# Adjacency mixer on eight cores: the loads of the adjacency read closed blocks of HBM

### What does this kernel compute?

```python
def _L0_gnn_ref(x, W, U, w_scale):           # W is adj, (8, 2048, 2048); x is (8, 2048, 64)
    Ws = 0.5 * (W + jnp.swapaxes(W, -1, -2))
    K = Ws * jax.nn.sigmoid(U @ U.T)[None, :, :]
    d = jax.lax.rsqrt(jnp.maximum(K.sum(axis=-1), 1e-12))
    K = K * d[:, :, None] * d[:, None, :]
    return w_scale * jnp.einsum('bnm,bmc->bnc', K, x)

def _L1_gnn_ref(X, adj, W, b, gamma, beta):  # three layers
    h = X
    for l in range(L):
        agg = jnp.einsum('bji,bjd->bid', adj, jnp.einsum('bnd,de->bne', h, W[l])) + b[l]
        h = jax.nn.relu(layer_norm(agg + h) * gamma[l] + beta[l])
    return h

h = jnp.maximum(_layernorm(x, axis=-1), 0.0)
x = x + _L0_gnn_ref(h, adj, U, w_scale)
h = jnp.maximum(_layernorm(x, axis=-1), 0.0)
x = x + _L1_gnn_ref(h, adj, W, b, gamma, beta)
```

### Which lines change?

The host now makes two flat arrays per core. `upper` holds, for each piece of the first stage in the order of its load, the [128, w] block of the adjacency and then that of its transpose, each with its 128 rows one behind the other; `lower` holds the blocks of the later loads in the same way. The kernel's loads take a closed block of 128 x w elements in place of 128 runs of w elements at a stride of 2048 elements. The tiles written in SBUF, the sizes, the number of transfers, their order and their waits stay.

```diff
+def upper_pieces(N):
+
+    T = N // P
+    return [(m, lo, hi) for m in range(T) for lo, hi in
+            (((m * P, N // 2), (N // 2, N)) if m < T // 2 else ((m * P, N),))]
+
+
+def lower_pieces(N):
+
+    T = N // P
+    return [(m, p * N // 2, min(m * P, (p + 1) * N // 2)) for p in range(2) for m in range(1 + p * T // 2, T)]
+
...
+            def rows_of(src, at, w):
+                return src[at:at + P * w].rearrange("(p w) -> p w", w=w)
+
+            UPPER = upper_pieces(N)
+            LOWER = lower_pieces(N)
+
             def load_row(m, q):
 
-                lo, hi = m * P, N
-                if m < SPLIT_ROWS:
-                    lo, hi = (lo, N // 2) if q == 0 else (N // 2, N)
-                sp.dma_start(Wt[:, m, lo:hi], adj[m * P:(m + 1) * P, lo:hi]).then_inc(w_in[m][q], 16)
+                i = [j for j, piece in enumerate(UPPER) if piece[0] == m][q]
+                lo, hi = UPPER[i][1:]
+                w, src = hi - lo, sum(2 * P * (b - a) for _, a, b in UPPER[:i])
+                sp.dma_start(Wt[:, m, lo:hi], rows_of(upper, src, w)).then_inc(w_in[m][q], 16)
                 at = row_at(m) - m * P
-                sp.dma_start(Kt[:, at + lo:at + hi], adj_t[m * P:(m + 1) * P, lo:hi]).then_inc(w_in[m][q], 16)
+                sp.dma_start(Kt[:, at + lo:at + hi], rows_of(upper, src + P * w, w)).then_inc(w_in[m][q], 16)
...
-                sp.dma_start(Wt[:, m, lo:hi], adj[m * P:(m + 1) * P, lo:hi]).then_inc(lower_in[m][p], 16)
+                src = sum(P * (b - a) for _, a, b in LOWER[:LOWER.index((m, lo, hi))])
+                sp.dma_start(Wt[:, m, lo:hi], rows_of(lower, src, hi - lo)).then_inc(lower_in[m][p], 16)
...
-    cores = [{"x": by_partition(x[b]), "adj": np.ascontiguousarray(adj[b]), "adj_t": np.ascontiguousarray(adj[b].T), **shared}
+    def piece_by_piece(arrays, pieces):
+
+        return np.concatenate([a[m * P:(m + 1) * P, lo:hi].reshape(-1) for m, lo, hi in pieces for a in arrays])
+
+    N = adj.shape[1]
+    cores = [{"x": by_partition(x[b]), "upper": piece_by_piece((adj[b], adj[b].T), upper_pieces(N)),
+              "lower": piece_by_piece((adj[b],), lower_pieces(N)), **shared}
              for b in range(CORES)]
```

More of the change, by code:

```diff
@@ L16, with adjacency_mixer @@
 LN_EPS = 1e-5
-def adjacency_mixer(nc, x, adj, adj_t, U, w_scale, W, bias, gamma, beta, out):
+U_RANK = 16
+def upper_pieces(N):
[5 more added lines that the diff above has]
+    return [(m, p * N // 2, min(m * P, (p + 1) * N // 2)) for p in range(2) for m in range(1 + p * T // 2, T)]
+def adjacency_mixer(nc, x, upper, lower, U, w_scale, W, bias, gamma, beta, out):
     fp32, bf16 = mybir.dt.float32, mybir.dt.bfloat16
@@ L23, in adjacency_mixer @@
     AX = mybir.AxisListType
-    N = adj.shape[0]
-    T = N // P
+    T = U.shape[1] // U_RANK
+    N = T * P
     C = x.shape[1] // T
-    R = U.shape[1] // T
+    R = U_RANK
     L = W.shape[1] // C
```

### What did one profiled run look like?

How to read it: one execution, slowest core, us unless ns; L and a number is a source line. 1 busy time by engine, 2 the same in 40 slices (tenths; PEclk the granted TensorE clock), 3 DMA queues, 4 the chain that set the end, 5 groups by cost and what they waited for, 6 DMA issues and landing times.

```text
span 203.8 us, 3047 instructions; the slowest of 8 cores (194.1 to 203.8 us)
## 1 busy us (share of the span) xinstructions
PE 160.0 (78%) x848; PEld 72.3 (35%) x848; DVE 101.3 (50%) x385; ACT 54.8 (27%) x137; POOL 46.2 (23%) x47
## 2 busy tenths in 40 slices
PE   0362227575498859999999999999999999999930
PEld 0330002212354334553553334343334344446620
DVE  2926381971776159863627203445403544505773
ACT  0573213243267635983111001111001011011000
POOL 2035310340524335235033000303000303000422
PEclk9999999579799979999999999999999999999996
DMA  4999999999899998299996000000000000000020
GB/s 97 163 284 219 232 252 233 177 245 209 250 153 216 312 339 274 67 281 301 371 344 253 2 0 0 0 3 0 0 0 0 0 3 2 0 0 3 0 77 26
DMA packets 12064, 27.46 MB, mean 135 GB/s; under 512 B 1808, under 2 KB 5136, under 8 KB 12048
## 3 DMA queue, kind: packets, MB, share of 16 engines
q1 hardware_dynamic: 12048, 27.27, 50.2%
HBM read 26.74 MB, written 0.52 MB: 134 GB/s over the span
## 4 chain that ended last, share of the span: by engine, by line
PE 60%; SPq 25%; DMA 9%; DVE 2%; issue 2%; POOLq 1%; ACT 0%; DVEq 0%; ACTq 0%
PE acc L384 38%; SPq L276 14%; SPq L274 10%; DMA k_upper<-adj_t 9%; PE acc L345 7%; PE turned L330 4%; PE gates L384 3%; PE turned L366 3%; PE acc L348 3%; PE gates L319 1%; PE turned L364 1%; POOLq L108 1%; DVE gates L622 0%; DVE k_upper L675 0%; DVE k_upper L579 0%
## 5 line engine op out<-in xcount | busy, mean ns | idle before, releaser
L384 PE MATMUL acc<-adjacency,k_upper 128*64 128x512 f32 (+1 forms) x384 | 77.2, 558 | 0.0
L384 PEld LDWEIGHTS acc<-adjacency,k_upper 128*64 128x64 f32 x384 | 27.8, 137 | 45.0 <-issue 42.7
L319 PE MATMUL gates<-u_right,u_left 128*128 128x512 bf16 (+3 forms) x40 | 16.9, 428 | 27.2 <-DVE k_upper L579 26.8
L569 DVE TENSOR_TENSOR k_upper<-k_upper,adjacency 128x512 f32<-128x512 f32 (+3 forms) x29 | 18.9, 650 | 26.8 <-DMA k_upper<-adj_t 26.8
L454 ACT ACTIVATE gates<-gates 128x512 f32<-128x512 f32 (+3 forms) x40 | 20.9, 524 | 32.3 <-PE gates L319 32.1
L547 POOL TENSOR_TENSOR rstd<-variance,minus_half 128x8 f32<-128x8 f32 (+1 forms) x7 | 12.1, 1730 | 75.4 <-DVE variance L615 71.2
L579 DVE SCALAR_TENSOR_TENSOR k_upper<-k_upper,gates 128x512 f32<-128x512 f32 (+3 forms) x40 | 23.6, 601 | 3.7 <-POOL k_upper L521 3.0
L675 DVE SCALAR_TENSOR_TENSOR k_upper<-turned,k_upper 128x64 f32<-128x64 f32 x48 | 7.5, 221 | 35.6 <-PE turned L366 35.5
L348 PE MATMUL acc<-k_upper,degree_h 128*64 128x512 f32 (+3 forms) x80 | 24.8, 620 | 0.0
L521 POOL TENSOR_TENSOR k_upper<-k_upper,adjacency 128x512 f32<-128x512 f32 x11 | 16.9, 1544 | 32.8 <-DMA k_upper<-adj_t 32.8
L461 ACT ACTIVATE adjacency<-turned 128x512 f32<-128x512 f32 (+3 forms) x36 | 18.7, 524 | 8.3 <-PE turned L330 7.8
(11 more groups left out here) (65 smaller groups left out, 121.6 us busy)
## 6 DMA issues: line engine op xcount, KB each, us to landing
adjacency<-adj SPq DMA_DIRECT2D x18, 512.0 KB, 12.1
k_upper<-adj_t SPq DMA_DIRECT2D x10, 512.0 KB, 20.3
adjacency<-adj SPq DMA_DIRECT2D x4, 448.0 KB, 12.1
adjacency<-adj SPq DMA_DIRECT2D x4, 384.0 KB, 13.1
adjacency<-adj SPq DMA_DIRECT2D x4, 320.0 KB, 12.7
adjacency<-adj SPq DMA_DIRECT2D x4, 256.0 KB, 11.3
k_upper<-adj_t SPq DMA_DIRECT2D x2, 448.0 KB, 17.2
k_upper<-adj_t SPq DMA_DIRECT2D x2, 384.0 KB, 18.3
```

Source lines behind the costliest of these rows:

```text
L319: nc.tensor.matmul(gates[:, u % GATES, 0:unit_cols(m, c)], ul[:, m * P:(m + 1) * P], ur[:, n0:n0 + unit_cols(m, c)], start=True, stop=True ...
L384: m = nc.tensor.matmul(acc_of(n)[a * C:(a + 1) * C, :], h[l][:, j * C:(j + 1) * C], Wt[:, j, c * CH + k0 * P:c * CH + k1 * P], start=(j == ...
L569: nc.vector.tensor_tensor(Kt[:, at:at + n], Kt[:, at:at + n], Wt[:, m, lo:lo + n], ALU.add).then_inc(summed, 1)
```

### How long did it take before?

| what | value |
|---|---|
| median of 3 runs | 207.08 us (205.81 to 207.21) |
| span of the profiled execution, slowest core (6) | 203.8 us |
| spans of the eight cores | 194.1 to 203.8 us |
| TensorE / VectorE / ScalarE / GpSimd busy | 160.0 / 101.3 / 54.8 / 46.2 us |
| read from HBM by that core | 26.74 MB |

### What was expected?

The prediction took the first stage to be bound by its loads' rate: a tenth more rate shrinks the 50 us from 10 to 60 by 4.5 us, and 207.1 - 4.5 gives about 202.6 us, range 195 to 209.

### Faster or slower?

The edit saved 9.6% of the run time.

The changed kernel takes 186.75 us (186.26 to 187.28, 4 runs) against 207.15 us before (4 runs): a ratio of 0.904, with a 95% interval of 0.900 to 0.908. The time forecast was 202.6 us, with a range of 195 to 209. The spans of the eight cores, 194.1 to 203.8 us before, are now 183.0 to 184.7 us.

A forecast was written before the change was run, and what follows sets the result against it.

The forecast's parts named there:

- the loads bound the first stage: First stage, slowest core: it waits for its loads, the last upper transfer landing at 71.98 us; VectorE waited 26.8 us.
- an earlier landing moves the end by as much: After the last upper landing: untouched TensorE work follows, so the end moves by the 4.5 us saved in loading.
- The direction, faster: Whole kernel: chance 0.56 for faster by over 1%, against 0.26 for within 1% and 0.18 for slower.
- the change acts through the rate alone: Loads: the change removes no byte, transfer or wait, and can act only through the rate at which loads come.
- the DMA engines were waiting for memory: First stage, two arrays read in turn: busy engines wait for memory, and an order memory likes better can raise the rate.
- if the rate rises by a tenth: Core 6's loads between 10 and 60 us: these 50 us shrink by 4.5 us, giving about 202.6 us.
- the best case of 197 us: All cores behave like core 0, with 17.0 us of waiting and a span of 194.1: 9.7 us less.
- a rate lower by a tenth: Loads between 10 and 60 us: the 50 us become 55.6 and the time 212 us.
- The rows read at a stride reached 353 GB/s: Later, lower loads at the same 8 KB stride: their rate meant nothing proved closed blocks the order memory likes better.
- The rival: First-stage loads: 16 engines walking one packed block meet in the same memory, 212 us; slower by over 1% had chance 0.18.

### Why was the prediction wrong?

**What the time came from.** The kernel before was slow in its first stage because its two arrays had rows 8,192 bytes apart and a size of 16 MiB each; together these held the loads to 226 to 289 GB/s per core between 10 and 60 us, and the closed blocks raised that to 317 to 320 GB/s on every core. The last upper transfer then lands at 53.65 us in place of 71.98, and the kernel takes 186.75 us in place of 207.15. That it takes both is shown by the strided layouts of the same loads: 8,192 bytes in arrays of 32 MiB 205.31 us (and in those of 16 MiB 205.2 to 205.6, the kernel before); 8,192 bytes in arrays of 17 MiB 191.55 us; 8,704 bytes in arrays of 32 MiB 190.45 us; 8,704 bytes in arrays of 17 MiB 188.16 us. Closed blocks take 186.20 us even in arrays filled up to 16 MiB with unread zeros, and 186.34 us without the filling, in two arrays. As a ratio to the kernel before they have an interval of 0.9035 to 0.9081 (with the filling), which lies below those of 191.55 us (0.9213 to 0.9386) and 190.45 us (0.9204 to 0.9331): closed blocks are better by some 2% than either half-cure.

**That the loads bound the first stage, and an earlier landing moves the end by as much: right.** The last landing on the chain of waits moved by 18.3 us and the span by 19.1 (203.8 to 184.7); the stretch behind the landing went from 131.8 to 131.1 us. VectorE's waiting for transfers fell from 26.8 us on the slowest core to 9.4. The direction, faster, was the one held likeliest; the time lies 8 us below the range of 195 to 209.

**That the change acts through the rate alone, and that the DMA engines were waiting for memory: right.** The 12,064 packets and their sizes are the same on both pages, and the engines' busy share between 10 and 60 us was 0.97 on core 6 at 227 GB/s and 1.00 at 320 GB/s. Only the addresses that they read had changed, so the busy time before held waiting that came from the layout.

**The size, "if the rate rises by a tenth", 4.5 us: this is the step that failed.** Over the 50 us from 10 to 60 the rate of core 6 rose by 320 / 227 = 1.41, not 1.1. The tenth was set between no gain and what the fastest core did (289 GB/s over the same 50 us), and the best case of 197 us took that core's whole behaviour as the ceiling. But that core lost by the same layout: with closed blocks it had 318 GB/s. The sum also counted 50 us, where the loads bound the stage until 71.98. With the measured rate the landing comes out, as an estimate from the traces: from 10 to 71.98 us core 6 had moved 14.4 MB at 232 GB/s, which at 320 GB/s take 44.9 us, 17.1 less; the first 10 us moved 1.8 MB in place of 1.3, worth another 1.5. That is 18.6 us, and 18.3 were measured.

A better ceiling stood in the profile before: 353 GB/s on core 6 from 100 to 110 us, with rows strided in the same way, but from one array. An estimate with it: the 50 us at 227 GB/s moved 11.4 MB, which at 353 GB/s take 32.2 us; 17.8 us less than 207.1 is 189.3 us. The 353 GB/s were named in the argument and left out of the sum. That 189.3 comes so near to 186.75 is partly luck, as the rate came out lower and the stretch was longer: with the 320 GB/s that were reached the same 50 us give 35.5 us and a time of 192.6.

Two smaller slips changed nothing. The prediction put core 6 at 211 to 242 GB/s between 10 and 60 us, and its stretches of 10 us had 211 to 252. And the time for a rate lower by a tenth is 207.1 + 5.6 = 212.7 us, not 212.

**"The rows read at a stride reached 353 GB/s", taken as a doubt about the gain: misread.** It showed that a stride of 8,192 bytes alone doesn't hold the rate down to 242 GB/s. It didn't show that two arrays read in turn at that stride cost nothing, and that was the case in the first stage. The profile before has the two side by side, two arrays in turn at 242 GB/s (10 to 20 us, core 6) and one array at 353, and that difference was the lead to follow. The stride isn't quite free even so: with closed blocks above and the lower loads put back to strided rows these loads ran at 277 to 325 GB/s between 80 and 90 us, against 308 to 336 as closed blocks. That cost no time, 186.17 us, as no engine waited for them.

**The rival, that packed blocks make the 16 engines meet in the same parts of memory, 212 us: it didn't happen.** The rate rose on all eight cores, from 226 to 289 GB/s to 317 to 320.

The Trainium skill, in "DMA: Bandwidth & Descriptors", section "Latency and other measured facts", has a row on HBM row pitches at large powers of two: with pitches from 512 KiB to 8 MiB copies ran at 207 down to 103 GB/s, where a padded pitch had 214, and it advises a padding of a few KiB or tiles laid out contiguously. The runs here agree with its direction at a far smaller pitch, 8 KiB (239 GB/s on core 6 in arrays of 32 MiB, 314 with each row 512 bytes longer), and with the second advice most clearly (317 to 320 GB/s on every core). They add that the pitch isn't the whole of it: with the pitch kept and the arrays 1 MiB longer the same core had 317, and the eight cores 302 to 317. The Trainium skill, in "HBM Reference", section "Specifications (TRN2)", puts the share of a core at about 358 GB/s when both cores of a pair stream. The 317 to 320 GB/s over 50 us and the 353 on core 6 lie under it; core 7 had 365 between 60 and 70 us before the change, and no run shows what the core that shares its memory did to that.

**What stays open.** Why size and pitch act together. It fits that transfers in flight at the same time meet in the same part of HBM when all their addresses differ by powers of two, but no run showed an address or a bank. Nor do the runs tell whether the meeting is between the two arrays of one core or between the two cores of a pair: the array size moved both. Why one core was hit less than the others (core 0 with 289 GB/s before, core 7 with 298 in arrays of 32 MiB) isn't known either. That a larger size shifted the arrays' places is itself taken from the allocator going by size. Nor is a power of two in the pitch enough by itself: of the 24 closed blocks that the first stage reads of the adjacency, and of the 24 of its transpose, 10 each have rows 4,096 bytes apart; with arrays filled to 16 MiB the rate was still 319 to 322 GB/s. There the rows follow each other without a gap. And one array of 32 MiB in which the blocks of a piece lie 1 MiB apart, at 8,192 bytes, took 199.02 us, with only the later part of the upper loads fast on core 6; a rule that gives this number isn't at hand.

### What carries over to other kernels?

Where loads bound a stage and the rate differs between stretches or cores at the same packet sizes and the same busy share, take the best rate in the trace as the ceiling for what a better layout may bring, not the rate of the luckiest core in the slow stage; here the ceiling was 353 GB/s and 320 came. Two large arrays with rows at a pitch like 8,192 bytes and sizes like 16 or 32 MiB, read in turn, are suspect: lay their tiles out closed in the order of the loads, or, where the layout can't be touched, make the arrays longer at their end; here 1 MiB of unread zeros behind each brought 13.7 of some 19 us. Before a gain from a new layout is put down to the layout, put back the arrays' old sizes as a control.

### What did the runs show of the hardware that wasn't expected?

- Unread zeros behind an array change the time: the kernel with the same strided loads at 8,192 bytes took 205.2 us in arrays of 16 MiB, 191.55 in arrays of 17 MiB and 205.31 in arrays of 32 MiB.
- A DMA busy share near 1 held at 227 GB/s (0.97) and at 320 GB/s (1.00).
- The slow layout hit the cores unequally, and the closed blocks made them alike: the spans ran from 194.1 to 203.8 us before and from 183.0 to 184.7 us with closed blocks.
